# Writing out the loop over experts in a cross-attention and mixture-of-experts kernel

## The edit

The outer loop over pairs of experts is gone from the streams of all five engines: experts 1 to 7 are written out one after another, with the expert's number a constant. The inner loop over tiles, `over_tiles`, is left as it was in each of them.

```diff
     def over_experts(eng, first, body):
 
         first()
-        with eng.Fori(0, E // 2 - 1) as pair:
-            for i in range(2):
-                body(2 * pair + 1 + i, (1 + i) % 2)
-        body(E - 1, 1)
+        for e in range(1, E):
+            body(e, e % 2)
```

## What the kernel has to compute

```python
x = x + xattn(ctx_1024, layernorm(x), ...)       # 16 heads, (16, 256, 256) float32
x = layernorm(x)                                 # input of the experts
logits = jnp.einsum('bld,ed->ble', x, gate_weight)           # E = 8 experts
kth_val = jnp.sort(logits.reshape(-1))[expert_k - 1]
gates = logits * (logits >= kth_val)
h = gelu(jnp.einsum('bld,ehd->bleh', x, w1) + b1)            # H = 1024
y = jnp.einsum('bleh,edh->blde', h, w2) + b2.T[None, None]
out = jnp.einsum('blde,ble->bld', y, gates)      # added to the x before the layernorm
```

## Where the time went without the edit

| what | before |
|---|---|
| time, median of 3 runs | 2037.54 us (2036.14 to 2040.79) |
| profiled execution: its own time | 2031.7 us |
| profiled execution: span of the core | 2029.9 us |
| mean granted TensorE clock | 0.973 |
| TensorE (PE) matmuls busy | 1872.9 us, 92% of the span |
| VectorE (DVE) busy | 1188.9 us, 59% |
| ScalarE (ACT) busy | 688.6 us, 34% |
| GpSimd (POOL) busy | 360.6 us, 18% |
| instruction DMA queues q8 and q14 | 58 packets, 0.95 MB and 38 packets, 0.30 MB |

### Profiler output for the unedited kernel

The page is one execution under the profiler, slowest core; times in us unless marked ns, Lnnn a source line. Parts: engine busy times, 40 slices in busy tenths (PEclk is TensorE's granted clock), DMA queues, the critical chain, the costliest instruction groups (busy, mean ns, idle before and its releaser), DMA issues.

```text
span 2029.9 us, 37788 instructions
## 1 busy us (share of the span) xinstructions
PE 1872.9 (92%) x12842; PEld 1658.8 (82%) x12842; DVE 1188.9 (59%) x2494; ACT 688.6 (34%) x1317; POOL 360.6 (18%) x625
## 2 busy tenths in 40 slices
PE   3888888888389999999999999999999999999998
PEld 2777667676278889999999899999989999999998
DVE  3999899899377675444544444444444444444444
ACT  2667666666222222222222222222222222222222
POOL 4344444444300031100110110011001101100000
PEclk9999999899689999999999999999999999999999
DMA  4665655655100020010001001000100100000000
GB/s 91 85 92 93 82 85 89 84 86 68 52 4 0 1 83 1 0 42 1 1 0 42 2 0 41 1 1 0 42 2 0 41 1 1 0 0 11 21 21 32
DMA packets 80592, 65.91 MB, mean 32 GB/s; under 512 B 38665, under 2 KB 75633, under 8 KB 78449
## 3 DMA queue, kind: packets, MB, share of 16 engines
q1 hardware_dynamic: 80496, 64.66, 17.2%
HBM read 30.98 MB, written 8.39 MB: 19 GB/s over the span
## 4 chain that ended last, share of the span: by engine, by line
PE 70%; DVE 1%; issue 1%; ACT 0%; DVEq 0%; ACTq 0%
PE psum L1002 35%; PE psum L989 35%; DVE stage L945 0%; ACT h_raw L825 0%; DVE h_hi L891 0%; PE psum L1029 0%; PE psum L1049 0%; DVE h_lo L893 0%; DVE w_lo L865 0%; ACT w_hi L817 0%; DVE x L901 0%; PE psum L1039 0%; DVE bit L939 0%; DVE tried L941 0%; DVE accept L935 0%
## 5 line engine op out<-in xcount | busy, mean ns | idle before, releaser
L825 ACT ACTIVATE h_raw<-psum,b 128x512 f32<-128x512 f32 x512 | 351.9, 687 | 1092.6 <-PE psum L989 1092.6
L891 DVE CAST h_hi<-h_raw 128x512 fp32r<-128x512 f32 x512 | 224.4, 438 | 700.1 <-ACT h_raw L825 696.2
L1002 PE MATMUL psum<-w_hi,h_hi 128*128 128x256 f32 x2048 | 575.9, 281 | 3.9 <-issue 2.1
L1002 PE MATMUL psum<-w_hi,h_lo 128*128 128x256 f32 x2048 | 575.0, 281 | 0.0
L1002 PE MATMUL psum<-w_lo,h_hi 128*128 128x256 f32 x2048 | 574.6, 281 | 0.0
L989 PE MATMUL psum<-x2T_hi,w_hi 128*128 (+1 forms) x1024 | 409.5, 400 | 9.5 <-DVE w_lo L865 4.9
L1002 PEld LDWEIGHTS psum<-w_hi,h_hi 128*128 128x128 f32 x2048 | 384.5, 188 | 28.6 <-DVE h_lo L893 3.5
L1002 PEld LDWEIGHTS psum<-w_lo,h_hi 128*128 128x128 f32 x2048 | 390.7, 191 | 18.9
L989 PE MATMUL psum<-x2T_lo,w_hi 128*128 (+1 forms) x1024 | 405.1, 396 | 0.0
L989 PE MATMUL psum<-x2T_hi,w_lo 128*128 (+1 forms) x1024 | 399.0, 390 | 0.0
L1002 PEld LDWEIGHTS psum<-w_hi,h_lo 128*128 128x128 f32 x2048 | 384.5, 188 | 0.0
(11 more groups left out here) (140 smaller groups left out, 1456.7 us busy)
## 6 DMA issues: line engine op xcount, KB each, us to landing
q_stk<-q_hi SPq DMA_DIRECT2D x64, 128.0 KB, 4.2
k_stk<-k_hi SPq DMA_DIRECT2D x64, 128.0 KB, 5.0
stage<-in_w1T SPq DMA_DIRECT2D x8, 1024.0 KB, 4.7
stage<-in_w2T SPq DMA_DIRECT2D x8, 1024.0 KB, 6.8
x<-in_x SPq DMA_DIRECT2D x16, 256.0 KB, 2.6
ctx_raw<-in_ctxT SPq DMA_DIRECT2D x16, 256.0 KB, 3.4
k_stk<-k_lo SPq DMA_DIRECT2D x32, 128.0 KB, 5.0
q_stk<-q_lo SPq DMA_DIRECT2D x32, 128.0 KB, 5.5
```

Source lines behind the costliest of these rows:

```text
L825: act.activation(h_raw[j % 2][:], h_bank[j % HB], ACT.Gelu_apprx_tanh, bias=b1_now[s][:, j:j + 1]).then_inc(gelu_done, 1)
L891: dve.tensor_copy(h_hi[j % HN][:], h_raw[j % 2][:]).then_inc(h_hi_done, 1)
L1002: last = pe.matmul(y_bank[y][:, c, :], a[j % HN][:, tok], m[s][:, j, :], start=(j == 0 and i == 0 and c % 2 == 0), stop=(j == JC - 1 and i ...
```

## Timing with the edit

Change in run time: -0.44%.

| what | before | after |
|---|---|---|
| median of the runs | 2034.93 us (2029.26 to 2040.79, 8 runs) | 2026.03 us (2022.26 to 2029.07, 8 runs) |
| ratio, 95% interval | | 0.9956 [0.9939, 0.9973] |
| profiled execution: time, span | 2031.7, 2029.9 us | 2026.18, 2024.4 us |
| stage of the experts in the trace | 1459.25 us | 1451.32 us |

The kernel is faster by 8.9 us, with an interval from 5.5 to 12.4 us. With five more runs than the prediction had, the time before is 2034.93 us and no longer 2037.54 us.

What follows compares the result with a forecast made beforehand. The prediction took TensorE to set the time in the experts. Removing waits of 4.6 + 2.1 us and twice 0.26 us of slower matmuls gains 7.2 us; from 2037.54 us it forecast 2030.4 us, range 2026 to 2037 us.

Steps and rivals of the forecast that it cites:

- That TensorE sets the time among the experts: In two 200 us stretches of the experts TensorE is busy throughout, VectorE about 95 us, ScalarE 49 us.
- That these are the outer loop's two jumps: Issue waits of 4.6 and 2.1 us from 600 us on were read as TensorE running dry at both jumps back.
- The term of 7.2 us: Gain at the outer loop's two jumps: waits of 4.6 + 2.1 us, plus twice 0.26 us of slower hidden matmuls.
- The step that failed: In the experts, register arithmetic, waits and loop bookkeeping taken from engines other than TensorE are worth nothing by themselves.
- Running into new code is free: Falling through into written-out code, as from expert 1 to 2 or into expert 7, seems to cost nothing.
- The feared case: Fourteen inner-loop jumps in seven experts cost 3.6 us each: 50 us, less 7 us gained, 2081 us; slower by over 0.2%: 0.07.

## Looking back

### Why the kernel got faster, and by more than the prediction's sum

The main cause is that TensorE's two jumps back to the head of the outer loop are gone. Each branch took 3.7 us, emptied TensorE's queue, and set the steps behind it back by 3.75 and 3.90 us. With TensorE alone written out the stage of the experts fell from 1459.25 to 1454.23 us; with VectorE too, which jumped at the same places, it fell to 1451.51 us, and with all five engines to 1451.32 us.

The trace shows what the engines wait for behind such a jump: a packet of an instruction queue. In each of the eight long branches of TensorE, in the four traces that keep its loop, a packet of 16,384 bytes starts on instruction queue q8 between 0.9 and 1.2 us after the branch starts and takes 0.9 to 1.3 us, and the branch ends 1.35 to 1.49 us after the packet has ended. The DMA packets moved during the first long branch of the kernel before, from 1119.46 to 1123.13 us:

```profile
q8 instruction: 1, 0.02, 2.2%
```

With TensorE alone written out, no packet of q8 starts between 1117.7 and 1139.3 us. The second wait behind a jump, the one ahead of the output matmuls, has its packet as well: in the kernel before one starts at 1123.90 us and takes 0.96 us, and the instruction that came late follows at 1126.3 us. A shift of TensorE's code by 40 instructions removed this second wait at both jumps and left the first, and a jump of twice the length, with no inner loop behind it, cost no more (3.26 and 3.43 us). At VectorE's jumps, in the four traces that keep its loop, it is a packet of 8,192 bytes on queue q14 that starts 1.0 us after the branch, and the next instruction comes 1.3 to 1.4 us after the packet. The profile doesn't say what a packet holds; that it is the code at the jump's target is read from its queue and its time.

The Trainium skill, "Runtime: NRT & Kernel Launch", section "Instruction fetch mechanics", says that a taken branch whose target is outside the window of code at hand forces a fetch of the target's page before execution goes on, and that code comes in blocks of 16 KiB. The trace agrees: branches of 3669 and 3768 ns with one packet in each, and 0.95 MB in 58 packets on q8, 16.4 KB each. For VectorE the size differs: the packets at its jumps are of 8,192 bytes.

Point by point:

- That TensorE sets the time among the experts held: it is busy 200.00 us of 200.00 us in the stretches that had holes before.
- TensorE waited for nothing that the profile names in two places, twice each: 4.6 us ahead of the hidden matmuls and 2.1 us ahead of the output matmuls. That these are the outer loop's two jumps held, by the branch records and by the kernel in which only TensorE keeps its loop (ratio 0.9995 [0.9983, 1.0007] to the kernel before).
- The term of 7.2 us for them was too small. It counted the waits and the slower hidden matmuls; the twelve output matmuls behind the second wait were slower too, 1.65 us instead of 1.41 us, and the steps around the jumps were 7.65 us late. The whole stage gained 7.93 us.
- The step that failed put the loop work of the other engines at nothing, because VectorE and ScalarE are busy less than half the time and only a hole in TensorE's stream counts. VectorE jumped back at the same place, and its next instruction came some 2.9 us later. In each step TensorE's output matmuls need the h_lo that VectorE makes from ScalarE's result, so VectorE's gap becomes a hole in TensorE's stream where it is longer than VectorE's lead. While TensorE was dry itself this cost little: with TensorE's loop kept, writing out the four others shortened the stage by 0.75 us. With TensorE's loop alone gone, the gap held TensorE up by 1.35 and 1.34 us, 2.7 us in all. So 2.7 us of the 7.93 us hang on VectorE's jumps going too. That the sum came out at about the right size was partly luck: the change happened to remove VectorE's jumps as well, and the same reasoning would have promised 7 us for a change to TensorE alone, which brought 5.0 us.
- Running into new code is free here, as forecast: no issue wait is left with seven experts written out.
- The feared case, inner jumps that stop being free in a larger program, did not come: they take at most 208 ns after the change.
- The time forecast, 2030.4 us, is 4.4 us over the measured 2026.03 us, which lies at the lowest edge of the range. 2.6 us of it are the starting point, 2037.54 us from three runs against 2034.93 us from eight; 1.8 us are the gain, 7.1 us by the time forecast (the sum itself gives 7.2 us) and 8.9 us measured. Of those, the traces show 7.9 us in the stage of the experts. The last 1.0 us is smaller than the interval and not assigned to anything.

### What to carry to other kernels

Look at the branch record of the engine that sets the time: here a loop whose jump back took 3.7 us was worth writing out, and one whose jump took 0.2 us left no hole. Then look for the same gap on the engines that feed it, between the branch and the next instruction: a gap hidden behind the first engine's can become the new limit when that one goes. A mean busy share (VectorE's was 59%) says nothing of a single gap of 3 us.

### What the runs showed of the hardware that had not been expected

A far jump shows differently by engine: on TensorE the branch record itself is 3.3 to 3.8 us long, on VectorE it is 56 ns and a gap of some 2.9 us follows it. ScalarE's jump shows neither: its branch takes 45 ns in the kernel before, and its next record starts 0.2 us later (1117.4 and 1117.7 us).

After such a wait TensorE's granted clock fell at some jumps and not at others. In the kernel with TensorE's code shifted by 40 instructions, the clock behind the second jump (the last three columns are clock, DMA share and GB/s):

```profile
1486.00:1488.00 2.00, 0.33 (x1) 0.33 (x2) 1.58 (x5) 0.00 (x0) 0.00 (x0) 0.94 0.06 12
1488.00:1490.00 2.00, 2.00 (x6) 1.52 (x6) 0.00 (x0) 0.00 (x0) 0.00 (x0) 0.50 0.01 4
1490.00:1492.00 2.00, 2.00 (x13) 1.91 (x12) 0.57 (x2) 0.69 (x1) 0.00 (x0) 0.71 0.00 0
1492.00:1494.00 2.00, 2.00 (x14) 1.75 (x13) 0.55 (x1) 0.29 (x1) 0.00 (x0) 1.00 0.00 0
```

TensorE had stood idle for 2.25 us, and its matmuls of 512 columns then took 0.63 us at a granted clock of 0.50 (1.2 GHz) instead of 0.40 us at 1.00 (2.4 GHz); that step was 1.65 us late. The kernel with TensorE alone looped shows the same behind its first jump, a granted clock of 0.50 after an issue wait of 2.1 us. In the kernel before, a wait of the same 2.25 us at the first jump left the clock at 1.00:

```profile
1123.00:1125.00 2.00, 1.20 (x5) 1.02 (x6) 0.71 (x2) 0.00 (x0) 0.00 (x0) 1.00 0.04 12
```

So the price of one far jump on TensorE ranged from 2.26 to 4.06 us in these runs, by where its target lies in the code and whether the clock falls.
